# A state-space recurrence whose batch matrices are loaded whole, double-buffered, and whose output matrices are spread on Pool

### What is the reference?

```python
u = conv1d_causal(rmsnorm(xn) @ Win + b_in, conv_w) + conv_b      # 512 channels, 4 taps
def step(h, u_t):                       # h: (batch, 512, 16)
    h = einsum('bdr,drs->bds', h, A) + u_t[:, :, None] * Bv[None]
    y = einsum('bds,ds->bd', h, Cv)
    return h, y
_, ys = scan(step, 0, u)                # 1024 steps
attn = ys @ Wout + b_out + xn
```

### What was edited?

The Toeplitz tile `TM`, the scan matrices `DL` and the output matrices (`Yc`, compact) get two buffers, and each is loaded for a whole batch in one or two transfers instead of four or eight. `TM` is no longer block-diagonal: a channel of the lower 64 rows and one of the upper 64 rows stand side by side as 64 + 16 columns, and the local products are two matmuls on 64 rows each, into different PSUM banks, where one matmul on 128 rows stood. The state-input matrices are stored without their zeros and are placed by one ScalarE copy a batch. The block-diagonal output matrices `YB` are made on Pool, as product of `Yc` and a 0/1 mask, once the carried products of the batch before are done. The first steps' outputs move from Pool to VectorE and behind the first batch's scan, and the loads of the start come in another order.

```diff
-MW = P + 2 * NST
+MW = T + NST
...
-        TM = sb("TM", [P, GB, PG4, MW])
-        QGR = sb("QGR", [P, 2, GB, PG4, 2 * NST])
+        TM = sb("TM", [P, 2, GB, PG4, MW])
+        QGR = sb("QGR", [P, 2, GB, PG4, NST])
-        DL = sb("DL", [P, SCANS, GB, P])
+        DL = sb("DL", [P, 2, SCANS, GB, P])
+        Yc = sb("Yc", [P, 2, GB, T])
+        own = sb("ownR", [P, CG])
...
-            def toeplitz(k, j):
+            def toeplitz(k, q):
                 for e in range(2):
-                    sp.dma_start(TM[e * T:(e + 1) * T, j, :, e * T:(e + 1) * T],
-                                 bass.AP(table, k * (GB * CG * P) + j * (CG * P) + e * P,
-                                         [[1, T], [2 * P, PG4], [1, T]])).then_inc(s_T[j], 16)
+                    sp.dma_start(TM[e * T:(e + 1) * T, q, :, :, 0:T].rearrange("p j i c -> p (j i) c"),
+                                 bass.AP(table, k * (GB * CG * P) + e * P, [[1, T], [2 * P, GB * PG4], [1, T]])).then_inc(s_T[q], 16)
...
-            def scan_matrices(k, l):
-                sp.dma_start(DL[:, l, :, :], stash_d[at(k), l, :, :, :].rearrange("a p j c -> p (a j) c")).then_inc(s_D[l], 16)
-
-            def output_matrices(k):
-                for c in range(CG):
-                    sp.dma_start(YB[c * NST:(c + 1) * NST, :, c, :],
-                                 stash_y[at(k), c * NST:(c + 1) * NST, :, :].rearrange("a p j c -> p (a j) c")).then_inc(s_Yb, 16)
+            def scan_matrices(k, q):
+                sp.dma_start(DL[:, q, :, :, :].rearrange("p l j c -> p l (j c)"),
+                             stash_d[at(k), :, :, :, :].rearrange("a l p j c -> p (a l) (j c)")).then_inc(s_D[q], 16)
+
+            def output_matrices(k, q):
+                sp.dma_start(Yc[:, q, :, :], stash_y[at(k), :, :, :].rearrange("a p j c -> p (a j) c")).then_inc(s_Yc[q], 16)
...
             def body(k, q, more, n):
                 if more >= 2:
-                    wait_apart(sp, s_Qc, GB * (k + 1), s_passed)
+                    wait_apart(sp, s_Qc, k + 1, s_passed)
                     state_input_matrices(k + 2, q)
-                if more >= 1:
-                    for j in range(GB):
-                        wait_apart(sp, s_lev, SCANS * k + j + 1, s_passed)
-                        scan_matrices(k + 1, j)
-                        if more >= 2:
-                            wait_apart(sp, s_main, GB * (k + 1) + j + 1, s_passed)
-                            toeplitz(k + 2, j)
-                    wait_apart(sp, s_car, GB * (k + 1), s_passed)
-                    output_matrices(k + 1)
+                    wait_apart(sp, s_main, GB * (k + 1), s_passed)
+                    toeplitz(k + 2, q)
+                    wait_apart(sp, s_Yb, k + 1, s_passed)
+                    output_matrices(k + 2, q)
+                    wait_apart(sp, s_lev, SCANS * (k + 1), s_passed)
+                    scan_matrices(k + 2, q)
...
+            def spread(k, q, loads):
+
+                pool.wait_ge(s_Yc[q], 16 * loads)
+                if not isinstance(k, int) or k > 0:
+                    pool.wait_ge(s_car, GB * k)
+                dims = [P, GB, CG, T]
+                nc.gpsimd.tensor_tensor(YB[:], Yc[:, q, :, :].unsqueeze(2).to_broadcast(dims),
+                                        own[:].unsqueeze(1).unsqueeze(3).to_broadcast(dims), ALU.mult).then_inc(s_Yb, 1)
+
+            for j in range(GB):
+                gather(0, j)
+            pool.wait_ge(s_off, 16 * 2 * KI)
+            for l in range(7):
+                a = l % 2
+                nc.gpsimd.tensor_tensor(BT[:, 1 - a, :, 0:KLEN], BT[:, a, :, 0:KLEN], BT[:, a, :, (1 << l):KLEN + (1 << l)],
+                                        ALU.add).then_inc(s_bt, 1)
+                pool.wait_ge(s_bt, l + 1)
+            pool.wait_ge(s_c, 32)
+            spread(0, 0, 1)
+            for j in range(GB):
+                gather(1, j)
 
             def body(k, q, more, n):
                 if more >= 2:
                     for j in range(GB):
                         gather(k + 2, j)
+                if more >= 1:
+                    spread(k + 1, 1 - q, n)
...
-            def place(k, q, j, n):
-
-                if j == 0:
-                    act.wait_ge(s_Qs[q], 16 * n)
-                if not isinstance(k, int) or k > 0:
-                    act.wait_ge(s_main, GB * (k - 1) + j + 1)
-                nc.scalar.activation(TM[:, j, :, P:MW], QGR[:, q, j, :, :], ACT.Copy).then_inc(s_Qc, 1)
+            def place(k, q, loads):
+
+                act.wait_ge(s_Qs[q], 16 * loads)
+                if not isinstance(k, int) or k > 1:
+                    act.wait_ge(s_main, GB * (k - 1))
+                nc.scalar.activation(TM[:, q, :, :, T:MW].rearrange("p j i s -> p (j i) s"),
+                                     QGR[:, q, :, :, :].rearrange("p j i s -> p (j i) s"), ACT.Copy).then_inc(s_Qc, 1)
...
-            nc.vector.memset(TM[:], 0.0).then_inc(s_clear, 1)
             nc.vector.memset(HX[:, :, :, 0:BATCH], 0.0).then_inc(s_clear, 1)
...
             def body(k, q, more, n):
                 for l in range(SCANS):
                     scan(k, q, l)
+                if isinstance(k, int) and k == 0:
+                    first_outputs()
                 for j in range(GB):
                     output(k, q, j)
...
                 for i in range(PG4):
-                    last = nc.tensor.matmul(psM[j % 2][:, i // 2, (i % 2) * MW:(i % 2 + 1) * MW], US[:, j, i, :], TM[:, j, i, :],
-                                            start=True, stop=True, skip_group_check=True)
+                    for e in range(2):
+                        half = slice(e * T, (e + 1) * T)
+                        last = nc.tensor.matmul(psM[j % 2][:, e, i * MW:(i + 1) * MW], US[half, j, i, :], TM[half, q, j, i, :],
+                                                start=True, stop=True, skip_group_check=True)
                 last.then_inc(s_main, 1)
...
             for j in range(GB):
-                main(0, j)
+                main(0, 0, j, 1)
...
             turn(0)
-            pe.wait_ge(s_first, 16 * 8)
-            pe.wait_ge(s_rtc, 2)
-            for w in range(2):
-                for j in range(KI):
-                    last = nc.tensor.transpose(psC[w][:, j, :], FX[:, w, j, :], ident[:])
-                last.then_inc(s_rt, 1)
-
             def body(k, q, more, n):
                 for l in range(SCANS):
-                    scan(k, q, l)
+                    scan(k, q, l, n - q)
                     if more >= 1:
-                        main(k + 1, l)
+                        main(k + 1, 1 - q, l, n)
+                if isinstance(k, int) and k == 0:
+                    first_turned()
                 carried(k, q, 0)
                 carried(k, q, 1)
```

More of the change, by code:

```diff
@@ L184, in phase1 @@
         s_z = sem("p1_zero_tile")
-        s_zst = sem("p1_spare_rows_zeroed")
+        s_zst = sem("p1_spare_rows_zeroed_and_first_responses_stored")
         s_tail = sem("p1_tail_places")
@@ L194, in phase1 @@
         s_BZ = sem("p1_start_vectors_placed")
-        s_kst = sem("p1_first_responses_stored")
         NCONST = 11
@@ L256, in _ @@
                     sp.dma_start(bass.AP(dram, x * PG4 * P + T - 1, [[CG * P, NG], [P, PG4], [1, TAPS - 1]]),
-                                 kk[x * NG:(x + 1) * NG, w, :, :]).then_inc(s_kst, 16)
-            sp.wait_ge(s_zst, 16 * (NE + 2))
+                                 kk[x * NG:(x + 1) * NG, w, :, :]).then_inc(s_zst, 16)
+            sp.wait_ge(s_zst, 16 * (NE + 2) + 64)
             sp.wait_ge(s_tst, 16 * NE)
-            sp.wait_ge(s_kst, 64)
         @block.gpsimd
@@ L744, in powers_and_experts @@
         KT = [sb(f"KT{z}", [2 * CG, GB, T - 1]) for z in range(2)]
-        QG = sb("QG", [P, 2, GB * CG // 2, 2, NST])
+        QG = sb("QG", [P, 2, GB * PG4, NST])
         psA = [pb(f"psA{z}", [P, GB, P]) for z in range(2)]
@@ L846, in store_responses @@
                 sp.dma_start(stash_q[at(k), :, :].rearrange("a p c -> p (a c)"),
-                             QG[:, z, :, :, :].rearrange("p i e s -> p (i e s)")).then_inc(s_str[z], 16)
+                             QG[:, z, :, :].rearrange("p i s -> p (i s)")).then_inc(s_str[z], 16)
             def store_square(h, z, n):
@@ L914, in _ @@
                 act.dma_start(W[:, k, :], t["wr"][:, k, :]).then_inc(s_w, 16)
-            act.wait_ge(s_clear, 5)
+            act.wait_ge(s_clear, 4)
             def body(h):
@@ L933, in power @@
                             last = nc.scalar.activation(
-                                QG[e * T:(e + 1) * T, z, :, e, :],
+                                QG[e * T:(e + 1) * T, z, :, :],
                                 psB[z][0:T, :, :].rearrange("p j c -> p (j c)").rearrange("p (i e s) -> p i e s", e=2, s=NST)[:, :, e, :],
@@ L950, in _ @@
         def _(dve):
-            nc.vector.memset(QG[:], 0.0).then_inc(s_clear, 1)
             for z in range(2):
@@ L955, in _ @@
             dve.wait_ge(s_c, 16 * NCONST)
```

(125 more changed lines are left out.)

### What did one profiled run look like?

One profiled execution on the slowest core, in us unless ns is written; L12 is line 12 of the kernel. 1 busy time (PEld: TensorE's weight loads), 2 busy tenths in 40 slices (PEclk: granted clock), 3 DMA queues, 4 the chain that ended last, 5 costly groups with the idle time before them and its releaser, 6 DMA issues. The chain is left out here.

```text
span 1366.7 us, 32073 instructions
## 1 busy us (share of the span) xinstructions
PE 1083.5 (79%) x7724; PEld 774.9 (57%) x7725; DVE 728.8 (53%) x2733; ACT 470.9 (34%) x1569; POOL 584.0 (43%) x862
## 2 busy tenths in 40 slices
PE   5787878878781298898998999556777777899897
PEld 2444444444440176676776777454566656577775
DVE  4667666666753376656656656403333333455554
ACT  2444444443440032232232232122222222266664
POOL 4656666665657023123123123142222222077776
PEclk9989888998975599999999999778989888899999
DMA  5222222222221544544544544634443444277776
GB/s 166 82 84 81 92 77 83 86 84 85 77 84 54 192 139 155 171 136 155 167 137 149 168 136 156 157 92 114 113 114 104 108 107 110 80 204 209 202 208 172
DMA packets 186391, 173.93 MB, mean 127 GB/s; under 512 B 81670, under 2 KB 156839, under 8 KB 186024
## 3 DMA queue, kind: packets, MB, share of 16 engines
q1 hardware_dynamic: 172296, 133.50, 32.6%
q0 software_dynamic: 12288, 33.57, 8.0%
q10 hardware_dynamic: 1760, 6.30, 1.2%
HBM read 92.54 MB, written 80.74 MB: 127 GB/s over the span
## 5 line engine op out<-in xcount | busy, mean ns | idle before, releaser
L1058 PE MATMUL psYE<-W,XTE 128*128 x576 | 161.7, 404 | 10.0 <-issue 3.6
L456 PE MATMUL psU<-WIN,XT 128*128 128x512 f32 x256 | 157.1, 747 | 0.0
L1441 PE MATMUL psM<-TM,US 128*128 128x160 f32 x512 | 96.7, 341 | 71.4 <-ACT YL L1360 56.1
L1296 POOL COPY US<-U 128x512 f32 (+1 forms) x64 | 67.9, 1066 | 194.0 <-PE psM L1441 193.9
L291 POOL DMA_INDIRECT rows<-XN,posu x128 | 128.1, 1001 | 46.7 <-issue 36.0
L1593 POOL DMA_INDIRECT G<-results,pos x128 | 126.3, 987 | 39.6 <-issue 38.1
L888 POOL TENSOR_TENSOR DT<-XR,own 128x512 f32<-128x512 f32 x80 | 84.5, 1056 | 134.6 <-ACT XR L924 134.6
L1624 PE MATMUL psO<-WO,YT 128*128 128x256 f32 x512 | 125.0, 387 | 13.8 <-DVE O L1687 13.6
L1441 PEld LDWEIGHTS psM<-TM,US 128*128 128x128 f32 x512 | 84.6, 219 | 73.5 <-issue 73.5
L1416 DVE TENSOR_TENSOR U<-psC,YL 128x512 f32 (+1 forms) x64 | 64.0, 1040 | 116.1 <-PE psC L1474 116.1
L1058 PEld LDWEIGHTS psYE<-W,XTE 128*128 128x128 f32 x576 | 100.1, 194 | 41.1 <-issue 30.9
(11 more groups left out here) (196 smaller groups left out, 2211.7 us busy)
## 6 DMA issues: line engine op xcount, KB each, us to landing
XE<-rows SPq DMA_DIRECT2D x144, 128.0 KB, 2.0
results<-YE SPq DMA_DIRECT2D x144, 128.0 KB, 1.9
DL<-stash_d SPq DMA_DIRECT2D x64, 256.0 KB, 2.8
stash_d<-Dsq SPq DMA_DIRECT2D x48, 256.0 KB, 2.1
X<-in_x SPq DMA_DIRECT2D x64, 128.0 KB, 2.1
partial<-acc SPq DMA_DIRECT2D x64, 128.0 KB, 2.2
TM<-responses SPq DMA_DIRECT2D x128, 64.0 KB, 2.8
R<-partial SPq DMA_DIRECT2D x62, 128.0 KB
```

The lines of the kernel that those rows point to most:

```text
L456: last = nc.tensor.matmul(psU[q][:], XT[:, q, k, :], WIN[:, k, :], start=(k == 0), stop=(k == KD - 1))
L1058: last = nc.tensor.matmul(psY[q][:], XTE[:, q, k, :], W[:, k, bass.ds(col, D)], start=(k == 0), stop=(k == KD - 1))
L1296: nc.gpsimd.tensor_copy(US[:, j, :, :].rearrange("p i (c b) -> p i c b", b=BATCH), src.rearrange("p (b c) i -> p i c b", b=BATCH)).then_in ...
L1441: last = nc.tensor.matmul(psM[j % 2][:, i // 2, (i % 2) * MW:(i % 2 + 1) * MW], US[:, j, i, :], TM[:, j, i, :], start=True, stop=True, ski ...
```

### What were the times without the change?

| what | value |
|---|---|
| median of 3 runs | 1380.04 us (1371.11 to 1380.87) |
| profiled execution: its own time, span of its trace | 1369.47 us, 1366.7 us |
| busy over the span: PE, PEld, DVE, ACT, POOL | 79%, 57%, 53%, 34%, 43% |
| granted clock of TensorE, mean | 0.900 |
| stretch 900 to 1000 us: PE, DVE, ACT, POOL busy; clock | 68.0, 27.0, 23.7, 32.5 us; 0.85 |
| stretch 1000 to 1100 us: PE, DVE, ACT, POOL busy; clock | 80.5, 35.0, 28.3, 22.4 us; 0.86 |

### What did the forecast say?

TensorE and VectorE were taken to set 11.9 us of a 17.7 us batch, the rest being waits for data. Batches give back 61 to 68 us, the start about 8: some 70 to 75 off 1380, so 1307 us, range 1285 to 1345.

### What happened to the run time?

Change in run time: -5.0%.

| | before | after |
|---|---|---|
| median of 4 runs | 1379.69 us (1371.11 to 1380.87) | 1307.82 us (1305.13 to 1314.39) |
| span of the profiled execution | 1366.7 us | 1303.0 us |
| a batch of the recurrence (13 of them, scan sum to scan sum) | 17.66 us | 12.56 us |
| start of the recurrence to the second scan sum | 62.9 us | 59.9 us |

The time after is 0.9497 of the time before (95% interval 0.9452 to 0.9541). A scan sum is here the first sum that VectorE makes for the scan of a batch; the time from one to the next is a batch.

What follows compares the result with a forecast made beforehand.

Steps and rivals of the forecast that it cites:

- The 13 batches at 12.5 to 13 us each, 61 to 68 us won: Recurrence: 13 batches fall from 17.7 us each, near the 11.92 us of a batch without loads, giving back 61 to 68 us.
- The wait is the state-input load queued behind eight issues of the output matrices: Sync queue: eight issues hold it 6.00 us, ScalarE waits 6.97 us for the load behind them; this wait should go.
- Pool: 4.2 us for the spread, within the batch: Pool: four times 1056 ns for the spread, beside four gathers of about 1.07 us each; 8.5 us fit into a batch.
- Local products as two matmuls on 64 rows cost the same, or up to 0.9 us a group more: TensorE, local products: doubled matmuls cost the same if halves of different rows overlap, otherwise up to 0.9 us more a group.
- About 8 us won at the start: Recurrence start: loses waits for the cleared Toeplitz tile and first outputs, gains spread and offset sums; about 8 us won.

### Why the forecast total held, and which step did not

The main cause of the 72 us between the medians (63.7 us between the two profiled spans) is the sync engine's DMA queue. The recurrence takes the channels in 16 batches, and the queue loads the matrices of each. In the kernel before it had 21 issues a batch, 16.6 us of work in a batch of 17.66 us, while TensorE, where it waits for nothing, needs 12.1 us. The change cuts them to 5 issues and 2.9 us, so TensorE is never idle in the 13 steady batches, and a batch takes 12.56 us: 13 x 5.1 = 66.3 us. Three runs show that it is the queue's total work, not the number of buffers and not the spread on Pool as such. With the compact output load and the spread alone, and one buffer each for Toeplitz and scan matrices, a batch took 12.09 us and the kernel 1296.5 us. With the eight output issues back in the changed kernel, in place of one load and the spread, a batch stayed at 12.56 us, 1308.1 us in all. With all 21 issues back, but two buffers of Toeplitz and scan matrices kept, it was 15.57 us, and 1360.8 us in all, of which some 12 us lie in a longer start. The clock is part of the picture too: the same 990 matmuls of 13 batches took 182.5 us before, at a mean clock of 0.89, and 157.2 us at full clock with the compact output load alone; but the queue, with 16.6 us of work a batch, would hold TensorE up at full clock as well. No run changed the clock alone.

- *The 13 batches at 12.5 to 13 us each, 61 to 68 us won.* Right in size: 12.56 us and 66.3 us. The floor was read from one batch that ran without any load (11.92 us), and a batch at the floor comes out the same whatever held it up before; that reading carried the forecast.
- *The wait is the state-input load queued behind eight issues of the output matrices; their removal and the double buffers take it away.* The queue was the right place, but the cause was too narrow. With only that load moved ahead of the eight issues a batch still took 16.47 us, since the queue then worked without a wait and the carried products waited for the output matrices instead. And the double buffers as such gave nothing in the batches; what came with them was whole-batch transfers, fewer issues. The Trainium skill, page "Perfetto Trace Analysis", section "What "DMA-bound" means", lists this limit: the issuing engine's track is solid with DMA slices. The trace agrees, 1.07 us of pause behind 16.9 us of issues. The same section says that large descriptors are what matters for it. Here the rows of the Toeplitz load stayed at 64 numbers, 256 bytes, and whole-batch transfers still cut its issues from 5.7 us to 1.42 us a batch, so the number of issues matters as well; the measurement decides.
- *Pool: 4.2 us for the spread, within the batch.* It took 3.62 us, and TensorE, busy for all of the 13 batches, never waited for it there.
- *Local products as two matmuls on 64 rows cost the same, or up to 0.9 us a group more (four groups a batch).* No working stood beside the 0.9 us. A pair of scan level and local products became 0.09 us longer, 0.35 us a batch; with the rest it is 0.47 us, 12.56 against 12.09 us with full rows. No run changed the row halves alone. With the compact output load alone, on full rows, the kernel is 11 us faster than with the whole change (medians; 7 us of it in the recurrence's trace). The Trainium skill, page "TensorEngine Tiling (Array Packing)", section "Key Properties", states that tiles can load weights and multiply in parallel, and that changing the tiling mode drains TensorE. The first agrees with sixteen half matmuls in 1.12 us against eight full ones in 1.26; the second would fit the longer groups, but no run here isolates it.
- *About 8 us won at the start.* This step failed: 3.1 us, from the start of the recurrence to the scan sum of its second batch. The first scan sum did come earlier, 22.6 instead of 35.1 us after the start, but the second then came 37.3 us later instead of 27.9. The forecast named the spread and the offset sums ahead of Pool's gathers for the second batch, yet priced neither them nor the clock. TensorE waited 5.9 us for the scan matrices ahead of the first scan and 9.65 us for the gathers behind it. The granted clock was 0.50, the 1.2 GHz level, from 902 to 937 us, and all eight groups of the first batch took 2.0 us, where they take 1.1 us at full clock: some 7 us, an estimate from these two, as no run kept the clock up. With the second batch's gathers and Toeplitz load put ahead, the start fell by 6.9 us in the trace, at the same half clock; the gathers alone moved it by 0.8 us. The first outputs, moved to VectorE ahead of the first carried products, add 5.4 us of waiting. The 3.1 us go with the output matrices and not with the new order of the start: the old order took 62.9 us with eight output issues and 59.4 us with the compact load, the new order 62.9 and 59.9 us (one trace each).
- The total met the forecast, 1307.8 against 1307 us, though the start gave 5 us less than said and the wait was another than said. Runs of one kernel lie up to 15 us apart (1370.7 to 1385.3 us for the kernel before, in one series), so that closeness is in part luck.

### What carries over to other kernels?

Add up the issue time of a DMA queue over one round of the loop, gaps included, and hold it against the work of the busiest engine; if it is longer, the queue is the loop, whichever load the trace names as the last wait. Here the cheapest cut, from 21 issues to 14, was enough, and more buffers did not help by themselves. A round of the loop that happens to have no loads gives the floor for free: 11.92 us here, against 12.09 us in the best run.

### What did the runs show of the hardware?

- The time of an issue on the sync queue did not go with its bytes. In the steady batches an issue of the output matrices, 16 KB on 16 partitions, took 0.73 to 0.75 us; one of the scan matrices, 256 KB on 128 partitions, 0.34 us, and four times that in one issue 0.38 us; one of the Toeplitz matrices took 0.70 us for 64 KB and 0.71 us for 256 KB. The slow ones write rows of 256 bytes on 16 or 64 partitions, the fast ones rows of 2 KB on 128; no run separates these two. At the start of the changed kernel, behind four issues that took 6.09 us, the one for the scan matrices took 2.62 us.
- Landing grew with the transfers: the scan load from 2.8 to 5.7 us, the Toeplitz load from 2.8 to 6.2 us in the median. Loaded two batches ahead, that was never waited for by TensorE in the steady part.
- Pool made 2048 products a row in 3.62 us, 1.77 ns each, where products of 512 took 1056 ns, 2.06 ns each, though both its operands are broadcast.
- At the start, where TensorE idled between short stretches of work, its granted clock was 0.50 through a whole batch, also where it worked without a gap: in the run with the second batch's gathers and Toeplitz load put ahead it had idled 8.3 us, was then busy for 17.6 of the 23.0 us from 915 to 938 us (the rest is the one wait for the first outputs), and had 0.50 over all of them. It was back at 1.00 in the steady batches.
